# Graph attention layer: weighted sums issued in quarters, row updates one tile later, layer norm of the rows on ScalarE

## What was changed

TensorE: each tile's 48 summing matmuls become four calls of `weigh` for one group of four node blocks each, and the first of them now stands between the second turned group and the last score chunk of the next tile. The first turned group moves ahead of the second score chunk. VectorE: the product with the adjacency row is made in two halves, each with its own signal; `take_rows` for a tile moves one tile later and stands behind the last `low`; the row scale stays with its tile as `row_scale`. Normalising moves from VectorE (subtract, multiply) to ScalarE (scale and shift), for which VectorE negates the mean and GpSimd multiplies it by the inverse root. At the start of the layer, the exponential of the node logits on ScalarE moves behind the first row exponential, and tile 1 is written out separately, with the node softmax (`node_attention`) in it.

```diff
--- before.py
+++ after.py
@@ -569,6 +569,7 @@
             nmax = sb(lay, "nmax", [P, 2])
             Z = sb(lay, "Z", [P, 2])
             scale1 = sb(lay, "scale1", [P, 2])
+            shift1 = sb(lay, "shift1", [P, 2])
         with ExitStack() as lay:
             ST = sb(lay, "ST", [P, 92 * P])
         arow = flat_ring[:, 0:2 * N].rearrange("p (s n) -> p s n", s=2)
@@ -671,7 +672,7 @@
 
             def load(t, s):
                 if t >= 2:
-                    sp.wait_ge(weighted, t - 1)
+                    sp.wait_ge(weighted, 2 * (t - 1))
                 sp.dma_start(arow[:, s, :], adj_rows[t, :, :])\
                   .then_inc(arow_loaded[s], 16)
 
@@ -712,43 +713,46 @@
                                         ST[:, at:at + P], ident[:, :])
                 last.then_inc(scored, 1)
 
-            def turn(t, s, g):
-
-                if g == 0:
-                    pe.wait_ge(weighted, t + 1)
+            def turn(t, g):
+
+                if g % 2 == 0:
+                    pe.wait_ge(weighted, 2 * t + g // 2 + 1)
                 if t * NU + g >= 2:
                     pe.wait_ge(turned_high, t * NU + g - 1)
                     pe.wait_ge(turned_low, t * NU + g - 1)
                 for r in range(UJ):
                     jt = UJ * g + r
                     last = pe.transpose(PS[:, 4 + g % 2, r * P:r * P + P],
-                                        S[:, s, jt * P:jt * P + P], ident[:, :])
+                                        S[:, t % 2, jt * P:jt * P + P], ident[:, :])
                 last.then_inc(turned, 1)
 
-            def weigh(t, s):
-
-                if t >= 2:
+            def weigh(t, g):
+
+                if g == 0 and t >= 2:
                     pe.wait_ge(rows_read1, t - 1)
-                for g in range(NU):
-                    pe.wait_ge(turned_low, t * NU + g + 1)
-                    for r in range(UJ):
-                        jt = UJ * g + r
-                        for n, (w, u) in enumerate(((WH, UH), (WH, UL), (WL, UH))):
-                            last = pe.matmul(PS[:, 6 + s, 0:D], w[:, jt, :], u[:, jt, :],
-                                             start=(jt == 0 and n == 0),
-                                             stop=(jt == NT - 1 and n == 2))
-                last.then_inc(summed, 1)
-
-            def tile(t, s):
+                pe.wait_ge(turned_low, t * NU + g + 1)
+                for r in range(UJ):
+                    jt = UJ * g + r
+                    for n, (w, u) in enumerate(((WH, UH), (WH, UL), (WL, UH))):
+                        last = pe.matmul(PS[:, 6 + t % 2, 0:D], w[:, jt, :], u[:, jt, :],
+                                         start=(jt == 0 and n == 0),
+                                         stop=(jt == NT - 1 and n == 2))
+                if g == NU - 1:
+                    last.then_inc(summed, 1)
+
+            def tile(t):
                 score(t, 0)
+                turn(t - 1, 0)
                 score(t, 1)
-                turn(t - 1, 1 - s, 0)
                 score(t, 2)
-                turn(t - 1, 1 - s, 1)
+                turn(t - 1, 1)
+                weigh(t - 1, 0)
                 score(t, 3)
-                turn(t - 1, 1 - s, 2)
-                turn(t - 1, 1 - s, 3)
-                weigh(t - 1, 1 - s)
+                turn(t - 1, 2)
+                turn(t - 1, 3)
+                weigh(t - 1, 1)
+                weigh(t - 1, 2)
+                weigh(t - 1, 3)
 
             for c in range(NC):
 
@@ -758,17 +762,30 @@
                 score(0, c)
             pe.wait_ge(job_act, len(jobs))
             pe.wait_ge(job_dve, len(jobs))
-            tile(1, 1)
-            tile(2, 0)
-            for g in range(1, NT // 2 - 1):
-                tile(g * 2 + 1, 1)
-                tile(g * 2 + 2, 0)
-            tile(NT - 1, 1)
+            for c in range(NC):
+                score(1, c)
+            for g in range(NU):
+                turn(0, g)
+            for g in range(NU):
+                weigh(0, g)
+            for t in range(2, NT):
+                tile(t)
             pe.wait_ge(masked, NT * NC)
             left_rows(pe, 0)
-            for g in range(NU):
-                turn(NT - 1, 1, g)
+            turn(NT - 1, 0)
+            turn(NT - 1, 1)
+            turn(NT - 1, 2)
+            weigh(NT - 1, 0)
+            turn(NT - 1, 3)
             weigh(NT - 1, 1)
+            weigh(NT - 1, 2)
+            weigh(NT - 1, 3)
+
+        def normalise_row(act, t):
+
+            act.wait_ge(roots1, 2 * t + 2)
+            act.activation(X[:, t, :], X[:, t, :], ACT.Identity, bias=shift1[:, t % 2:t % 2 + 1],
+                           scale=rstd[:, t % 2:t % 2 + 1]).then_inc(normed1, 1)
 
         def sum_dots(act, t):
 
@@ -781,10 +798,6 @@
         def _(act):
             for n in range(N_EARLY, len(jobs)):
                 job_high(act, n)
-
-            act.wait_ge(logit_gmax, 1)
-            act.activation(natt[:, :], logit[:, :], ACT.Exp, bias=small1[:, 2:3],
-                           accum_out=small1[:, 3:4]).then_inc(logit_exp, 1)
 
             def exponent(t, s):
                 act.wait_ge(max_ready, t + 1)
@@ -810,6 +823,9 @@
             for c in range(NC):
                 keep(0, c)
             exponent(0, 0)
+            act.wait_ge(logit_gmax, 1)
+            act.activation(natt[:, :], logit[:, :], ACT.Exp, bias=small1[:, 2:3],
+                           accum_out=small1[:, 3:4]).then_inc(logit_exp, 1)
             for t in range(1, NT - 1):
                 high(t - 1, 0)
                 keep(t, 0)
@@ -820,11 +836,14 @@
                 exponent(t, t % 2)
                 keep(t, 2)
                 keep(t, 3)
+                if t >= 2:
+                    normalise_row(act, t - 2)
                 if t >= 3:
                     sum_dots(act, t - 3)
             for g in range(NU):
                 high(NT - 2, g)
             exponent(NT - 1, 1)
+            normalise_row(act, NT - 3)
             sum_dots(act, NT - 4)
             high_half(act, 0, 0)
             high_half(act, 0, 1)
@@ -845,9 +864,12 @@
             pool.partition_all_reduce(small1[:, 4:5], small1[:, 3:4], P, RADD).then_inc(logit_sum, 1)
 
             def inverse_root(t, s):
-                pool.wait_ge(var1, t + 1)
+                pool.wait_ge(var1, 2 * t + 2)
                 pool.tensor_tensor(rstd[:, s:s + 1], rstd[:, s:s + 1], mhalf[:, 0:1],
                                    ALU.pow).then_inc(roots1, 1)
+                pool.wait_ge(roots1, 2 * t + 1)
+                pool.tensor_tensor(shift1[:, s:s + 1], shift1[:, s:s + 1], rstd[:, s:s + 1],
+                                   ALU.mult).then_inc(roots1, 1)
 
             def multiply(t):
 
@@ -910,14 +932,19 @@
             def weight_rows(t, s):
 
                 v.wait_ge(exp_ready, t + 1)
-                v.tensor_tensor(S[:, s, :], S[:, s, :], arow[:, s, :], ALU.mult).then_inc(weighted, 1)
-
-            def take_rows(t, s):
+                for half in range(2):
+                    cols = slice(half * N // 2, (half + 1) * N // 2)
+                    v.tensor_tensor(S[:, s, cols], S[:, s, cols], arow[:, s, cols],
+                                    ALU.mult).then_inc(weighted, 1)
+
+            def row_scale(t, s):
 
                 steps(v.reciprocal(scale1[:, s:s + 1], Z[:, s:s + 1]))
                 steps.wait()
                 steps(v.tensor_tensor(scale1[:, s:s + 1], scale1[:, s:s + 1], natt[:, t:t + 1], ALU.mult))
-                steps.wait()
+
+            def take_rows(t, s):
+
                 v.wait_ge(summed, t + 1)
                 Xt = X[:, t, :]
                 v.scalar_tensor_tensor(out=Xt, in0=PS[:, 6 + s, 0:D], scalar=scale1[:, s:s + 1],
@@ -927,32 +954,37 @@
                 v.wait_ge(steps.semaphore, steps.base + steps.count)
                 steps(v.bn_aggr(mv[:, s, :], stats[:, s, :]))
                 steps.wait()
+                if t >= 2:
+                    v.wait_ge(roots1, 2 * t - 2)
+                v.tensor_scalar(shift1[:, s:s + 1], mv[:, s, 0:1], -1.0, None, ALU.mult).then_inc(var1, 1)
                 v.tensor_scalar(rstd[:, s:s + 1], mv[:, s, 1:2], EPS_LN, None, ALU.add).then_inc(var1, 1)
 
-            def normalise_tile(t, s):
-                v.wait_ge(roots1, t + 1)
-                Xt = X[:, t, :]
-                v.tensor_scalar(Xt, Xt, mv[:, s, 0:1], rstd[:, s:s + 1],
-                                ALU.subtract, ALU.mult).then_inc(normed1, 1)
-
-            def tile(t, s, half):
-
-
-                if t >= 2:
-                    normalise_tile(t - 2, s)
+            def node_attention():
+
+                v.wait_ge(logit_sum, 1)
+                steps(v.reciprocal(small1[:, 5:6], small1[:, 4:5]))
+                steps.wait()
+                steps(v.tensor_scalar(natt[:, :], natt[:, :], small1[:, 5:6], None, ALU.mult))
+                steps.wait()
+
+            def tile(t):
+
+                s = t % 2
                 mask(t, s, 0)
+                low(t - 1, 1 - s, 0)
```

(41 more changed lines are left out.)

## The program it belongs to

```python
def _layernorm(x, axis=-1, eps=1e-05):
    m = jnp.mean(x, axis=axis, keepdims=True)
    v = jnp.var(x, axis=axis, keepdims=True)
    return (x - m) / jnp.sqrt(v + eps)
...
    def _L1_gnn_ref(x, adj, weight, bias, node_w, edge_w):
...
        node_att = jax.nn.softmax(x @ node_w, axis=0)
        h = x @ edge_w
        e = h @ h.T
        e = jnp.where(adj > 0, e, NEG_BIG)
        edge_att = jax.nn.softmax(e, axis=1)
        combined_att = node_att * edge_att
        support = x @ weight
        output = adj * combined_att @ support
        return output + bias
...
    x = _layernorm(x + _L0_gnn_ref(x, adj, L0_gnn_W, L0_gnn_b), axis=-1)
    x = _layernorm(x + _L1_gnn_ref(x, adj, L1_gnn_weight, L1_gnn_bias, L1_gnn_node_w, L1_gnn_edge_w), axis=-1)
    x = _layernorm(x + _L2_gnn_ref(x, adj, adj, L2_gnn_W_sa, L2_gnn_a_sa, L2_gnn_W_gcnb, L2_gnn_b_gcnb, L2_gnn_Wa, L2_gnn_ba, L2_gnn_Wb, L2_gnn_bb), axis=-1)
    x = _layernorm(x + _L3_gnn_ref(x, adj, L3_gnn_W, L3_gnn_b), axis=-1)
    return x
```

## Where the time went without the edit

| what | before |
|---|---|
| time, median of 3 (lowest to highest) | 761.83 us (760.19 to 764.09) |
| the profiled execution's own time | 760.34 us |
| its span in the profile | 758.6 us |
| PE busy | 674.9 us (89%) |
| PEld busy | 589.3 us (78%) |
| DVE busy | 611.8 us (81%) |
| ACT busy | 372.8 us (49%) |
| POOL busy | 180.2 us (24%) |
| DMA | 74.74 MB, 99 GB/s on average |

### Its profile

The page is one execution under the profiler, slowest core; times in us unless marked ns, Lnnn a source line. Parts: engine busy times, 40 slices in busy tenths (PEclk is TensorE's granted clock), DMA queues, the critical chain, the costliest instruction groups (busy, mean ns, idle before and its releaser), DMA issues.

```text
span 758.6 us, 10547 instructions
## 1 busy us (share of the span) xinstructions
PE 674.9 (89%) x3952; PEld 589.3 (78%) x3952; DVE 611.8 (81%) x1056; ACT 372.8 (49%) x603; POOL 180.2 (24%) x176
## 2 busy tenths in 40 slices
PE   6589799997999999887878978997998999899994
PEld 4579799997899888887866756886886888588883
DVE  3787968988788888888789877898888888877673
ACT  2234344533455646464577657575575553334330
POOL 3751680134013231313156000001001004600000
PEclk9699999999899999999899998999899899899998
DMA  9972003000313131313113311311311344254501
GB/s 315 381 274 78 0 6 149 1 1 1 112 56 111 56 112 57 111 57 111 56 57 91 111 56 55 111 57 55 111 55 57 112 166 132 84 193 140 192 9 49
DMA packets 36227, 74.74 MB, mean 99 GB/s; under 512 B 2769, under 2 KB 9553, under 8 KB 34129
## 3 DMA queue, kind: packets, MB, share of 16 engines
q1 hardware_dynamic: 36176, 74.07, 28.5%
HBM read 71.96 MB, written 2.10 MB: 98 GB/s over the span
## 4 chain that ended last, share of the span: by engine, by line
PE 28%; DVE 22%; issue 19%; POOL 6%; DMA 4%; ACT 4%; POOLq 0%; DVEq 0%; ACTq 0%; SPq 0%
PE PS L156 9%; PE PS L1416 8%; POOL row_dots L858 4%; DMA ring<-adjT 4%; PE PS L737 3%; PE PS L170 3%; DVE EM L1458 2%; DVE EL L1466 2%; PE PS L424 2%; DVE stats L184 1%; DVE ML L1127 1%; ACT ring L1168 1%; DVE ring L882 1%; POOL rstd L849 1%; PE PS L707 1%
## 5 line engine op out<-in xcount | busy, mean ns | idle before, releaser
L197 POOL TENSOR_TENSOR rstd<-rstd,mhalf 128x4 f32<-128x4 f32 x12 | 15.4, 1281 | 348.0 <-DVE rstd L192 348.0
L796 ACT ACTIVATE WH<-PS 128x512 fp32r<-128x512 f32 x64 | 37.9, 599 | 90.2 <-PE PS L724 90.2
L424 PE MATMUL PS<-UH,MH 128*128 128x256 f32 x256 | 76.2, 297 | 5.9 <-DVE ML L481 5.9
L1127 DVE TENSOR_TENSOR ML<-ring,MH 128x1024 fp32r<-128x1024 f32 x54 | 65.9, 1221 | 18.1 <-ACT MH L1211 17.4
L737 PE MATMUL PS<-UH,WH 128*128 128x256 f32 x256 | 75.0, 293 | 0.0
L424 PE MATMUL PS<-UL,MH 128*128 128x256 f32 x256 | 74.7, 292 | 0.0
L424 PE MATMUL PS<-UH,ML 128*128 128x256 f32 x256 | 74.6, 291 | 0.0
L737 PE MATMUL PS<-UL,WH 128*128 128x256 f32 x256 | 73.4, 287 | 0.0
L737 PE MATMUL PS<-UH,WL 128*128 128x256 f32 x256 | 73.3, 286 | 0.0
L156 PE MATMUL PS<-EH,UH 128*128 128x512 f32 x128 | 55.8, 436 | 7.0 <-DVE EL L1466 7.0
L1211 ACT ACTIVATE MH<-ring 128x1024 fp32r<-128x1024 f32 x32 | 34.0, 1061 | 56.6 <-PE PS L1416 45.4
(11 more groups left out here) (190 smaller groups left out, 2053.7 us busy)
## 6 DMA issues: line engine op xcount, KB each, us to landing
ring<-adjT SPq DMA_DIRECT2D x36, 1024.0 KB, 5.0
ring<-adj SPq DMA_DIRECT2D x16, 1024.0 KB, 4.8
A<-adjT SPq DMA_DIRECT2D x12, 1024.0 KB, 14.2
X<-x SPq DMA_DIRECT2D x4, 512.0 KB, 11.7
out<-X SPq DMA_DIRECT2D x4, 512.0 KB, 5.3
bias<-b SPq DMA_DIRECT2D x3, 128.0 KB, 4.2
A<-W_saT SPq DMA_DIRECT2D x1, 256.0 KB, 3.3
W0T_sb<-W0T SPq DMA_DIRECT2D x1, 256.0 KB, 3.6
```

The source lines that it names most:

```text
L424: last = pe.matmul(PS[:, 2 * c + i // 2, (i % 2) * D:(i % 2) * D + D], m[:, n % SLOTS0, cols], u[:, t, :], start=False, stop=(t == NT - 1 ...
L796: act.activation(WH[:, UJ * g:UJ * g + UJ, :].rearrange("p t i -> p (t i)"), PS[:, 4 + g % 2, :], ACT.Copy).then_inc(turned_high, 1)
L1127: eng.tensor_tensor(ML2[:, h % HS, :, :], raw, MH2[:, h % HS, :, :].bitcast(F32), ALU.subtract).then_inc(half_low, 1)
```

## A guess before measuring

The prediction took late tiles as bound by a loop of waits between TensorE and VectorE; about 3 us from the loop, 4 us at the layer's start and 1 us at its tail made 8 us less: 754.0 us, from 748.0 to 760.0.

## On the chip

The edit cost 9.0% of the run time.

The changed kernel takes 830.58 us (median of 4, 830.06 to 831.20), the kernel before 761.45 us (median of 4 beside it): ratio 1.0903, 95% interval 1.0873 to 1.0934. It is 9% slower, where 1% faster was forecast. Its profiled execution has a span of 828.3 us against 758.6 us.

The account below looks back on a forecast made before the run.

Parts of the forecast that it names:

- the loop: Second layer's tiles: waits between TensorE and VectorE, 12.0 us for tiles 8 to 14, about 3 us less over the loop.
- The quarter ahead of the last score chunk: Second layer's tiles: first quarter of the sums, 1.44 us, stands ahead of the last score chunk and behind the first low part.
- the strongest way to the other side: Quarter of the sums lengthens each of 13 tiles to about 13.1 us, giving 766 us; chance of slower 0.06.
- What VectorE saves: Second layer's tiles: two waits and the normalising leave VectorE, 2.1 us a tile; added work an estimated 0.3 us.
- The start of the layer: Second layer's start: with the exponentials swapped, the first adjacency product can begin near 187.5 us, 4 us earlier.
- The end of the layer: Second layer's tail: gains about 1 us, as ScalarE takes two normalisations.

## Afterwards

### Why the prediction was wrong

**The main cause.** The changed kernel is slower, 17.4 us a tile in place of 12.5, because ScalarE waits in the tiles of the second layer for four products of GpSimd that could have been made a tile earlier; call this wait the hold. The change takes the rows of a tile one tile later, and with them their inverse root on GpSimd; GpSimd's program still put the products of the tile before behind that inverse root, and ScalarE's program still summed those products in the same tile, ahead of the next tile's high parts. With GpSimd's two operations swapped and nothing else, the time fell from 830.58 to 767.66 us; with ScalarE's sums moved one tile on instead, to 770.99 us; with the rows taken early again, to 755.50 us. The kernel before had the same order on GpSimd at no cost, since its inverse roots came at the end of the tile before.

**The step that failed: the loop was followed through two engines only.** The prediction took the time of a tile from a loop of waits that lies on TensorE and VectorE alone: last score chunk, turned groups, low parts, rows, mask, adjacency product, first mask and low part, and the first quarter of the sums. It came to 12.0 us for late tiles. In that loop it put GpSimd and ScalarE at nothing, although the change hands them the normalising. The longest loop goes on from the rows to GpSimd (inverse root 1.46 us, shift 0.70, products 3.75) and ScalarE (sums 1.70, high part 0.49) before the first low part, and takes 17.4 us. With the rows taken early, so that GpSimd is out of the loop, a late tile measured 11.95 us. That is the forecast number, but partly by luck: the loop there runs over two high parts (1.09 us) and the row exponential (1.99 us) on ScalarE, which the prediction's list doesn't have. Neither engine is near its limit (GpSimd 26% and ScalarE 46% of the span), which is why the busy shares gave no hint; the order of their programs, which the diff extends on ScalarE and leaves as it was on GpSimd, did.

**Even without the products the loop is longer than forecast.** With GpSimd's order swapped a tile still takes 12.7 us, because inverse root, shift, normalising (0.60 us) and sums (1.60 us) stay between the rows and the next high part. GpSimd's operations also take longer where the change puts them. The inverse root took 0.55 us in a middle tile before and takes 1.46 us now: it used to run while VectorE waited for it, and now runs beside VectorE's mask bias. The shift takes 0.70 us, against 0.19 us with the rows taken early, and the four products 3.75 us, against 2.83 us before; these run beside VectorE's adjacency product. Of the 17.4 us this is 2.3 us; no run changed it alone.

**The quarter ahead of the last score chunk.** The prediction put the first quarter of the sums, now ahead of the last score chunk, into its loop at 1.44 us, and named it the strongest way to the other side, with tiles of 13.1 us and 766 us in all. Its direction was right: with GpSimd's order swapped, moving the quarter back behind the last turned group takes the time from 767.66 to 750.03 us, and a late tile from 12.7 to 11.0 us, whose chain of waits is then TensorE's own work. But in the changed kernel, behind the 4.36 us in which TensorE waits, it took 2.90 us, as the granted clock was 0.50 (1.2 GHz) there. With the hold gone it takes 1.67 us, at a granted clock of 1.00. So the hold costs more than the waiting itself. Of the 62 us between the spans of the changed kernel with and without the hold, 3.2 us in each of 13 tiles, some 41 us, are the products in the ring less the normalising that takes their place (3.75 less 0.60 us); 1.2 us a tile, some 16 us, are the slower quarter; 4 us lie at the end of the layer. This split is worked out from the two chains.

The Trainium skill's page "TensorE: Matmul & The Clock Gate", section "What's actually happening", says that the clock follows how busy TensorE has lately been; the clock of 0.50 behind the idle stretch agrees.

**What VectorE saves.** That the waits for sums and inverse root and the normalising leave VectorE was right: no such wait is left in the changed kernel from 213 to 440 us, and its busy time fell from 611.8 to 606.4 us. It was worth nothing while the ring set the time. With GpSimd's order swapped and the quarter moved back, so that TensorE's own work sets a late tile, the kernel takes 750.03 us, a gain of 1.7% over the kernel before, more than the 1% forecast. How much of that is VectorE's saving, no run separates.

**The start of the layer.** 4 us were forecast for swapping the two exponentials; from the logit maximum to the first adjacency product 3.8 us were won, and 3.2 us were left at the exponential of tile 1. This term held. The next tile took it back: from the exponential of tile 1 to that of tile 2 went 15.6 us, 12.6 before, and 14.1 us even with the quarter moved back behind the last turned group.

**The end of the layer.** 1 us less was forecast, because ScalarE takes two normalisations there; from the last row exponential to the end of the span 10.3 us more came. In the kernel after, the chain there runs over GpSimd: four products of 4.78 us, a low half of 2.76 us, the last inverse root and shift of 2.20 us, two more low halves, and products again, all in line, with ScalarE's sums behind them. Without the hold the end is still 6.4 us longer than before (388.6 us from the last exponential to the end with GpSimd's order swapped). With VectorE normalising again, and the hold left in, it is 385.4 us, 3.2 us longer than before (382.2 us): some 7 of the 10 us go with the normalising that the forecast took for a gain. No run was made on the end alone, so the rest is read from the chain only.

### What to carry to other kernels

When work moves by a tile on one engine, go through the programs of all engines that take part and ask of every instruction behind the moved one whether its own input was ready earlier: an engine that is busy a quarter of its time can hold the whole pipeline if something old stands behind something late. Follow the ring of dependences round until it comes back to its start, and take its length, not the busy times, as the time of a tile. A piece put between two links that are on that ring (here a quarter of the sums before the last scores) is paid in full, and here at half clock, as the ring left TensorE idle (2.90 in place of 1.67 us).

### What the runs showed of the hardware

A 128x1 power on GpSimd took 0.55 us while VectorE stood waiting for it, and 1.46 to 1.63 us beside VectorE's 1.22 us mask bias, in all runs that put the two side by side; these two lines of the kernel after show the overlap:

```profile
334.42 1.22 DVE L912 TENSOR_SCALAR bias_m<-ring 128x2048 f32<-128x2048 f32 x1
...
334.59 1.46 POOL L868 TENSOR_TENSOR rstd<-rstd,mhalf 128x1 f32<-128x1 f32 x1 [12.74 <-DVE rstd L960]
```

The power ends at 336.05 us, 0.4 us behind the bias. It matters what VectorE does, and not only that it works: in the changed kernel with the rows taken early again, the power ran beside VectorE's masks of the scores, which read PSUM, and took 0.55 us:

```profile
301.58 0.68 DVE L917 CUSTOM_DVE_ANT_0 ring<-PS,bias_m 128x512 f32<-128x512 f32 x1
...
301.74 0.55 POOL L868 TENSOR_TENSOR rstd<-rstd,mhalf 128x1 f32<-128x1 f32 x1 [8.36 <-DVE rstd L960]
```

The Trainium skill's page "SBUF — State Buffer", section "SBUF: two separate sides", says that VectorE, in some of its modes or with two inputs from SBUF, and GpSimd hold a pair of ports exclusively, so that one blocks until the other's instruction ends. The power's 0.9 us more beside the bias, and none beside the masks, fits that; in which mode the bias ran, no run here shows.
